# Moving a flag check and a rare second gather round in a graph layer: DVE looks later, POOL adds the rows itself

## The chip, the cores and the metric

The kernel runs on one core of a Trainium2 chip. The metric is device time in microseconds (us) of one execution. Engines are called PE (TensorE), DVE (VectorE), ACT (ScalarE), POOL (GpSimd) and SP (SyncE, which only issues transfers); each has its own instruction stream, and they meet through semaphores. The part of an engine that reads its instructions, waits for semaphores and handles registers and branches is called its sequencer.

## The reference

A graph layer is followed by a mixture of experts; the change touches only the gathering of neighbours in the graph layer. With 8192 rows of 256 channels:

```python
xn = layernorm(x)
Ab = adj > 0                                  # 8192 x 8192, each entry set with chance 0.000244
keep = Ab & (cumsum(Ab, axis=1) <= 64)
cnt = keep.sum(axis=1, keepdims=True)
nb_mean = (keep @ xn) / maximum(cnt, 1.0)
xj = leaky_relu(nb_mean @ W_nb.T + b_nb)
xi = leaky_relu(xn @ W_line.T + b_line)
x = x + xi + where(cnt > 0, xj, 0)
x = x + moe(layernorm(x))                     # 64 experts, 8 per row, and a shared one
```

A row has about two neighbours. Only a row with more than eight needs a further round.

## The kernel before

The program has three stages: the layer norm of x, written to DRAM as `xn_d`; a token stage over 64 tiles of 128 rows (up to about 1400 us); and an expert stage over 64 experts, which the change leaves alone.

In the token stage every engine runs the same step loop (`run_steps`, L31): step i works on tile i and, for later parts of the work, on tiles i-1 to i-4. The first 16 steps are written out, then a loop of 8 steps an iteration runs (`Fori`, L39), and the last steps are written out again. Two buffers of adjacency, signs and gathered rows alternate.

What one tile goes through:

- SP loads its 128 x 8192 int32 rows of adjacency (`adj_load`, L366). ACT turns them into signs in bf16 (`sign`, L578 to L584), with the row sums. It waits for `nbr_ready` of two tiles back, since the signs share a buffer.
- DVE counts (`find`, L801): L806 to L811 give the count and `full`, and the search L815 (`max_index`) finds the places of the first eight neighbours in 8200 columns.
- PE sums `full` over the rows (`count_full`, L1128), DVE turns that into integers (`flag_full`, L819): `flags` says for how many rows of the tile more than 8, 16, ... neighbours exist.
- POOL gathers (L491 to L510): eight indirect transfers, one for each place, from `xn_d` into `near`. A place without a neighbour leaves the zeros that ACT wrote there (`zero_near`, L572). Then POOL waits for the flags, loads the first one into a register, and branches. L510 signals `flag_loaded`, which lets DVE overwrite the flags.
- At the end of the same step DVE does `find_more` (L852): wait, load the flag (L857), branch (L858). If it is set, `one_more` (L826) strikes the places found (`match_replace`, L831), clears `more` (L832), searches again (L837), signals POOL, which sends eight gathers into `more`, and DVE adds the eight parts one after another to `near` (L847). Behind that, L871 writes `mean_diag`, a diagonal matrix of 1/count, and signals `nbr_ready`. Then follow the rest of a root and `normalize` (L975) of tile i-2, on which PE's L1198 waits.
- PE, one step later: transposes (L1148), 16 products of `near` with `mean_diag` (L1153; each is several entries in the trace), which both sum the eight parts and divide; then ACT copies the sums (L607), PE projects (L1162, L1165), and so on. Near the end of PE's step, L1198 transposes the normalized rows of tile i-2, ACT copies them (L644), and L1204 and L1216 multiply them.

DVE's own step is `step` at L996: `find`, `row_max` with `flag_full`, `graph_layer_and_route` (with L901, which waits for ACT's exp, L594), `gate_hidden`, `add_shared`, `find_more`, `normalize`. ACT's exp stands behind the sign of the next tile in ACT's order.

The expert stage adds its results with indirect transfers from on-chip memory to DRAM with an add (L550).

Of the kernel before, what the change touches and what calls it, by code (L numbers as in the profile page):

```python
# [45 lines left out]
def apart(eng):  # L46

    eng.nop(nofuse=True)
# [17 lines left out]
def graph_moe_kernel(nc, x, adj, w_nb_t, b_nb, w_line_t, b_line, gate_t, gate_b,  # L66
# [41 lines left out]
    with ctx:  # L108
# [46 lines left out]
        near = tsb("near", [P, 2, NBR, D])  # L155
        more = tsb("more", [P, NBR, D])
        idx = [tsb(f"idx{s}", [P, NBR], u32) for s in range(2)]
# [4 lines left out]
        full = tsb("full", [P, ROUNDS], bf16)  # L162
        flags = tsb("flags", [1, ROUNDS], i32)
        count = tsb("count", [P, 1])
# [101 lines left out]
        flag_ready = sem("flag_ready")  # L266
        flag_loaded = sem("flag_loaded")
        nbr_ready = sem("nbr_ready")
        near_in = [[sem(f"near_in{s}_{k}") for k in range(NBR)] for s in range(2)]
        more_in = [sem(f"more_in{k}") for k in range(NBR)]  # L270
# [179 lines left out]
        def _(pool):  # L450
# [25 lines left out]

            def gather(out_ap, idx_ap, signal):

                pool.indirect_dma_start(out=out_ap, out_offset=None, in_=xn_d,  # L479
                                        in_offset=bass.IndirectOffsetOnAxis(idx_ap, 0),  # L480
                                        bounds_check=T - 1, oob_is_err=False).then_inc(signal, 16)

            def gather_more():
                pool.reg_add(rounds, rounds, 1)
                done = pool.snap(rounds, min_val=1, max_val=NT * ROUNDS)
                pool.wait_ge(more_idx, done)
                apart(pool)
                for k in range(NBR):
                    gather(more[:, k, :], idx_more[:, k:k + 1], more_in[k])

            def step(i, valid):  # L491
                if valid(0):
                    pool.wait_ge(idx_ready, i.n + 1)
# [6 lines left out]
                    apart(pool)  # L500
                    some = pool.value_load(flags[0:1, 0:1], min_val=0, max_val=P)
                    with pool.If(some > 0):
                        gather_more()
                        again = pool.value_load(flags[0:1, 1:2], min_val=0, max_val=P)
                        with pool.If(again > 0):
                            with pool.Fori(1, ROUNDS) as r:
                                again = pool.value_load(flags[0:1, bass.ds(r, 1)], min_val=0, max_val=P)
                                with pool.If(again > 0):
                                    gather_more()
                    pool.nop().then_inc(flag_loaded, 1)  # L510

# [48 lines left out]
        def _(act):  # L560
# [158 lines left out]
        def _(dve):  # L719
# [77 lines left out]
            dve.reg_mov(rounds, 0)  # L797
            MORE = 12
            COUNT = 4

            def find(i):  # L801
# [12 lines left out]
                apart(dve)  # L814
                dve.max_index(idx[s][:, :], ones8[:, :], sign_sb[:, s, :]).then_inc(idx_ready, 1)  # L815
                link.wait()
                link.did(dve.reciprocal(inv_cnt[:, :], cnt1[:, :]))

            def flag_full(i):  # L819

                dve.wait_ge(full_summed, i.n + 1)
                if i.at_least(1):
                    dve.wait_ge(flag_loaded, i.n)
                dve.tensor_copy(flags[:, :], ps_full).then_inc(flag_ready, 1)

            def one_more(i):  # L826

                s = i.slot(2)
                link = Chain(dve, more_link, MORE * dve.snap(rounds, min_val=0, max_val=NT * ROUNDS))

                link.did(dve.match_replace(sign_sb[:, s, :], ones8[:, :], sign_sb[:, s, :], 0.0))  # L831
# [18 lines left out]
                assert link.n == MORE, link.n  # L850

            def find_more(i):  # L852

                s = i.slot(2)
                dve.wait_ge(flag_ready, i.n + 1)
                apart(dve)
                some = dve.value_load(flags[0:1, 0:1], min_val=0, max_val=P)  # L857
                with dve.If(some > 0):  # L858
                    dve.wait_ge(idx_ready, i.n + 1)
                    apart(dve)  # L860
                    one_more(i)
                    again = dve.value_load(flags[0:1, 1:2], min_val=0, max_val=P)
                    with dve.If(again > 0):
                        with dve.Fori(1, ROUNDS) as r:
                            again = dve.value_load(flags[0:1, bass.ds(r, 1)], min_val=0, max_val=P)
                            with dve.If(again > 0):
                                one_more(i)
                dve.wait_ge(count_link, COUNT * (i.n + 1))
# [127 lines left out]
            def step(i, valid):  # L996
                if valid(0):
                    find(i)
                if valid(3):
                    row_max(i.back(3), i if valid(0) else None, lambda: flag_full(i) if valid(0) else None)  # L1000
# [12 lines left out]
                if valid(0):  # L1013
                    find_more(i)
                if valid(2):
# [107 lines left out]
        def _(pe):  # L1123
# [14 lines left out]
            def step(i, valid):  # L1138
                if valid(1):
# [202 lines left out]
```

## Time and profile before

| What | Value |
|---|---|
| Median of three runs | 2630.38 us (2625.58 to 2630.57) |
| The profiled execution | 2631.45 us, of which its span is 2629.7 us |
| PE busy | 2172.3 us, 83% of the span |
| DVE busy | 1946.7 us, 74% |
| ACT busy | 1458.4 us, 55% |
| POOL busy | 1263.5 us, 48% |
| Chain of work that ended last | PE 73%, issue 10%, ACT 5%, DVE 4%, DMA 4% |

Busy shares are means over two very different halves. In the token stage DVE is the busiest engine by time (88 of 100 us from 1030 to 1130, say); in the expert stage PE is. A share does not tell which engine sets the pace: for that, the waits of an ordinary tile and those of the few flagged tiles are read apart. In the notation of the profile PEld is PE's weight load, DVEq and POOLq are sequencers, and "issue" is time in which an engine waited for nothing that the profile shows.

### The profile page before, as it was taken

The page shows a single profiled execution, that of the slowest core. Times are in us where ns is not written, and L with a number is a line of the kernel's source. Part 1 is how long each engine was busy: PE and PEld are TensorE (multiplying, and loading weights), DVE is VectorE, ACT ScalarE, POOL GpSimd, SP SyncE. Part 2 cuts the span into 40 slices and gives each one's busy share as a digit, 9 for nine tenths or more (in the row PEclk, how much of TensorE's full clock was granted, in tenths as well). Part 3 has the DMA queues.
Part 4 walks back from the last instruction along what each step waited for, and adds up shares of the span by engine and source line. Part 5 has one row for each costly group of instructions (what it writes and reads, how often), then busy time and mean ns, then how long its engine had stood idle before and what let it go on. Part 6 is the DMA issues. An engine that isn't in the chain of part 4 may idle for free.

```text
span 2629.7 us, 40356 instructions
## 1 busy us (share of the span) xinstructions
PE 2172.3 (83%) x11969; PEld 1713.5 (65%) x11969; DVE 1946.7 (74%) x4442; ACT 1458.4 (55%) x1859; POOL 1263.5 (48%) x1065
## 2 busy tenths in 40 slices
PE   0388848888488758887886899999999999999997
PEld 0255525555355435555553788888888888888886
DVE  6588878888788879888883676676676666666763
ACT  6466635666365536565651555555555555555553
POOL 0344434343334334444341366566666565565664
PEclk9899979999799979999997999999999999999999
DMA  8867636767376547676632566666666666666663
GB/s 349 343 264 283 256 149 239 280 256 271 128 288 247 224 164 291 244 290 247 258 137 69 156 151 164 154 150 165 154 152 156 156 156 155 154 158 155 150 163 38
DMA packets 209640, 523.58 MB, mean 199 GB/s; under 512 B 50851, under 2 KB 152674, under 8 KB 199127
## 3 DMA queue, kind: packets, MB, share of 16 engines
q1 hardware_dynamic: 110854, 408.14, 41.4%
q0 software_dynamic: 74880, 92.55, 19.0%
q10 hardware_dynamic: 23632, 19.95, 2.3%
q8 instruction: 85, 1.39, 0.2%
q14 instruction: 189, 1.54, 0.2%
HBM read 510.74 MB, written 63.06 MB: 218 GB/s over the span
## 4 chain that ended last, share of the span: by engine, by line
PE 73%; issue 10%; ACT 5%; DVE 4%; DMA 4%; ACTq 3%; POOL 1%; DVEq 0%; POOLq 0%; SPq 0%
PE bank L1248 14%; PE bank L1250 13%; PE bank L1249 13%; PE bank L1216 10%; PE bank L1153 8%; PE bank L1165 4%; PE bank L1162 2%; PE bank L1283 2%; PE bank L1204 1%; PE bank L1182 1%; ACT sums_t L607 1%; DMA near<-xn_d,idx 1%; ACTq L626 1%; ACTq L630 1%; DVE idx_more L837 1%
## 5 line engine op out<-in xcount | busy, mean ns | idle before, releaser
L479 POOL DMA_INDIRECT near<-xn_d,idx x512 | 513.4, 1003 | 780.9 <-DVE idx L815 573.3
L815 DVE FIND_INDEX8 idx<-ones,sign_sb 128x8 uint32<-128x8200 bf16 x64 | 556.3, 8692 | 0.0
L530 POOL DMA_INDIRECT gathered<-rows_d,slot_ids x256 | 288.3, 1126 | 414.9 <-DVE slot_ids L1052 312.1
L550 POOL DMA_INDIRECT out<-y_sb,add_ids x256 | 434.3, 1697 | 105.7 <-issue 84.6
L582 ACT ACTIVATE sign_sb<-adj_sb,minus_half 128x8192 bf16<-128x8192 int32 x64 | 455.2, 7112 | 22.7 <-DMA adj_sb<-in_adj 22.7
L1248 PE MATMUL bank<-slots_high,w_high 128*128 128x512 f32 x1024 | 405.9, 396 | 6.0 <-issue 2.8
L1250 PE MATMUL bank<-slots_high,w_low 128*128 128x512 f32 x1024 | 399.9, 391 | 0.0
L1249 PE MATMUL bank<-slots_low,w_high 128*128 128x512 f32 x1024 | 399.3, 390 | 0.0
L663 ACT ACTIVATE silu<-bank 128x512 f32<-128x512 f32 x256 | 151.9, 593 | 444.0 <-PE bank L1250 444.0
L1071 DVE TENSOR_TENSOR eh_sb<-silu,bank 128x512 f32<-128x512 f32 x256 | 175.1, 685 | 250.6 <-ACT silu L663 250.6
L1065 DVE TENSOR_TENSOR w_low<-w_sb,w_high 128x1024 fp32r<-128x1024 f32 x192 | 234.3, 1221 | 90.0 <-ACT w_high L683 89.3
L1248 PE MATMUL bank<-w_high,eh_high 128*128 128x256 f32 x1024 | 295.2, 288 | 2.9 <-issue 2.8
L1216 PE MATMUL bank<-ws_sb,xf_t 128*128 128x512 f32 x512 | 297.2, 735 | 0.0
L1249 PE MATMUL bank<-w_low,eh_high 128*128 128x256 f32 x1024 | 289.9, 283 | 0.0
L1250 PE MATMUL bank<-w_high,eh_low 128*128 128x256 f32 x1024 | 289.6, 283 | 0.0
L1153 PE MATMUL bank<-mean_diag,near 128*128 128x128 f32 x2048 | 248.2, 280 | 14.1 <-DMA near<-xn_d,idx 14.1
L1153 PEld LDWEIGHTS bank<-mean_diag,near 128*128 128x128 f32 x2048 | 240.9, 196 | 16.0 <-DMA near<-xn_d,idx 16.0
L1248 PEld LDWEIGHTS bank<-slots_high,w_high 128*128 128x128 f32 x1024 | 192.8, 188 | 45.6 <-issue 4.0
L1250 PEld LDWEIGHTS bank<-slots_high,w_low 128*128 128x128 f32 x1024 | 192.5, 188 | 41.3
L1249 PEld LDWEIGHTS bank<-slots_low,w_high 128*128 128x128 f32 x1024 | 192.9, 188 | 37.8
L1216 PEld LDWEIGHTS bank<-ws_sb,xf_t 128*128 128x128 f32 x512 | 113.6, 232 | 131.2 <-issue 129.8
L1248 PEld LDWEIGHTS bank<-w_high,eh_high 128*128 128x128 f32 x1024 | 196.3, 192 | 3.7 <-issue 3.2
(141 smaller groups left out, 3654.1 us busy)
## 6 DMA issues: line engine op xcount, KB each, us to landing
adj_sb<-in_adj SPq DMA_DIRECT2D x64, 4096.0 KB
w_sb<-in_w SPq DMA_DIRECT2D x192, 512.0 KB, 4.1
rows_d<-row ACTq DMA_DIRECT2D x64, 160.0 KB
sign_sb<-in_x SPq DMA_DIRECT2D x8, 1024.0 KB, 8.1
xn_d<-adj_sb SPq DMA_DIRECT2D x8, 1024.0 KB, 8.0
x_sb<-in_x SPq DMA_DIRECT2D x64, 128.0 KB, 2.2
xn_sb<-xn_d SPq DMA_DIRECT2D x64, 128.0 KB, 2.5
near<-xn_d,idx POOLq DMA_INDIRECT x512, 2.7
```

Source lines behind the costliest of these rows:

```text
L479: pool.indirect_dma_start(out=out_ap, out_offset=None, in_=xn_d, in_offset=bass.IndirectOffsetOnAxis(idx_ap, 0), bounds_check=T - 1, oob_i ...
L530: pool.indirect_dma_start(out=gathered[s][:, q, :], out_offset=None, in_=rows_d, in_offset=bass.IndirectOffsetOnAxis(slot_ids[t.slot(4)][: ...
L550: pool.indirect_dma_start(out=out, out_offset=bass.IndirectOffsetOnAxis(add_ids[t.slot(4)][:, q:q + 1], 0), in_=y_sb[t.slot(2)][:, q, :], ...
L582: act.activation(sign_sb[:, i.slot(2), 0:T], adj_sb[:, i.slot(2), :], ACT.Sign, bias=minus_half[:, :], scale=1.0, accum_out=sign_sum[:, i. ...
L815: dve.max_index(idx[s][:, :], ones8[:, :], sign_sb[:, s, :]).then_inc(idx_ready, 1)
L1065: return dve.tensor_tensor(low, value, high.bitcast(fp32), ALU.subtract)
L1071: dve.tensor_tensor(eh_sb[j % 2][:, :], silu_sb[j % 2][:, :], pe_h3[j % 2][:, :], ALU.mult)\
L1153: last = pe.matmul(ps_sums[:, DC + h, :], lhsT=near[:, s, k, h * P:(h + 1) * P], rhs=mean_diag[:, :], start=(k == 0), stop=(k == NBR - 1))
L1216: last = pe.matmul(ps[:, :], lhsT=xf_t[:, h, :], rhs=w[:, h, :], start=(h == 0), stop=(h == DC - 1))
L1248: pe.matmul(ps, lhsT=lh, rhs=rh, start=start, stop=False)
L1249: pe.matmul(ps, lhsT=lh, rhs=rl, start=False, stop=False)
L1250: return pe.matmul(ps, lhsT=ll, rhs=rh, start=False, stop=stop)
```

## The change

`find_more` for tile t is taken out of the end of DVE's step t and put into step t+1, right behind the dispatch of that step's search. What came after it (`mean_diag`) stays at the end of the step as `means`. A new semaphore `sign_free` tells ACT when the signs of a tile may be overwritten, in place of `nbr_ready`. In a further round DVE no longer clears `more`, waits for its gathers, or adds: POOL gathers with an add straight into `near`, awaits the eight transfers itself, and signals `more_taken`. For every tile POOL signals `near_whole` when its flags have been dealt with; POOL does that at the head of its next step, ahead of the next tile's gathers, and PE waits for it before its near step. The flags get two buffers. `more` is gone, and so is `flag_loaded`.

The diff, cut to its core:

```diff
-            def gather_more():
+            pool.nop().then_inc(more_taken, 1)
+
+            def gather_more(t):
                 pool.reg_add(rounds, rounds, 1)
                 done = pool.snap(rounds, min_val=1, max_val=NT * ROUNDS)
                 pool.wait_ge(more_idx, done)
                 apart(pool)
                 for k in range(NBR):
-                    gather(more[:, k, :], idx_more[:, k:k + 1], more_in[k])
+                    gather(near[:, t.slot(2), k, :], idx_more[:, k:k + 1], more_in[k], ALU.add)
+                for k in range(NBR):
+                    pool.wait_ge(more_in[k], 16 * done)
+                apart(pool)
+                pool.nop().then_inc(more_taken, 1)

             def step(i, valid):
+                if valid(1):
+                    t = i.back(1)
+                    pool.wait_ge(flag_ready, t.n + 1)
+                    apart(pool)
+                    some = pool.value_load(flags[0:1, t.slot(2), 0:1], min_val=0, max_val=P)
+                    with pool.If(some > 0):
+                        for k in range(NBR):
+                            pool.wait_ge(near_in[t.slot(2)][k], 16 * (t.round(2) + 1))
+                        gather_more(t)
...
+                    pool.nop().then_inc(near_whole, 1)
                 if valid(0):
                     pool.wait_ge(idx_ready, i.n + 1)
                     pool.wait_ge(near_zeroed, i.n + 1)
                     apart(pool)
                     for k in range(NBR):
                         gather(near[:, i.slot(2), k, :], idx[i.slot(2)][:, k:k + 1], near_in[i.slot(2)][k])
-
-                    pool.wait_ge(flag_ready, i.n + 1)
...
-                    pool.nop().then_inc(flag_loaded, 1)
...
             def sign(i):
                 act.wait_ge(adj_in[i.slot(2)], 16 * (i.round(2) + 1))
                 if i.at_least(2):
-                    act.wait_ge(nbr_ready, i.n - 1)
+                    act.wait_ge(sign_free, i.n - 1)
...
             def one_more(i):
...
                 link.did(dve.match_replace(sign_sb[:, s, :], ones8[:, :], sign_sb[:, s, :], 0.0))
-                link.did(dve.memset(more[:, :, :], 0.0))
                 link.wait()
                 link.did(dve.memset(sign_sb[:, s, T:T + NBR], 1.0))
                 link.wait()
+                earlier = dve.snap(rounds, min_val=0, max_val=NT * ROUNDS)
+                dve.wait_ge(more_taken, earlier + 1)
                 apart(dve)
                 link.did(dve.max_index(idx_more[:, :], ones8[:, :], sign_sb[:, s, :]))
                 link.wait()
                 apart(dve)
                 dve.nop().then_inc(more_idx, 1)
                 dve.reg_add(rounds, rounds, 1)
-                done = dve.snap(rounds, min_val=1, max_val=NT * ROUNDS)
-                for k in range(NBR):
-                    dve.wait_ge(near_in[s][k], 16 * (i.round(2) + 1))
-                for k in range(NBR):
-                    dve.wait_ge(more_in[k], 16 * done)
-                    link.did(dve.tensor_add(near[:, s, 0, :], near[:, s, 0, :], more[:, k, :]))
-                    link.wait()
...
             def step(i, valid):
                 if valid(0):
                     find(i)
+                if valid(1):
+                    find_more(i.back(1))
+                if valid(0):
+                    take_inverse(i)
...
                 if valid(0):
-                    find_more(i)
+                    means(i)
...
                     pe.wait_ge(nbr_ready, t.n + 1)
+                    pe.wait_ge(near_whole, t.n + 1)
```

`find_more` ends with `dve.nop().then_inc(sign_free, 1)`. `flag_full` now waits for `near_whole` of two tiles back in place of `flag_loaded`, and `take_inverse` is the reciprocal of the count that stood at the end of `find`.

## Rows read from the trace of the kernel before

**Rows 1.** Who waited for whom: total us, times, longest us.

```profile
PE bank L1204 <- ACT xf_t L644: 117.3, 64, 2.6
PE bank L1198 <- DVE row L975: 92.3, 3, 33.2
PE bank L1153 <- DMA near<-xn_d,idx: 14.1, 9, 3.4
...
DVE inv_sum L901 <- ACT e_sb L594: 63.8, 47, 4.2
DVE mean_diag L871 <- issue: 57.6, 61, 1.6
```

**Rows 2.** Timeline of PE, ordinary tiles: start us, length us, line; near steps only.

```profile
583.50 3.74 PE L1153 MATMUL bank<-mean_diag,near 128*128 128x128 f32 x32
...
621.10 3.74 PE L1153 MATMUL bank<-mean_diag,near 128*128 128x128 f32 x32
```

**Rows 3.** Timeline of DVE and then ACT, end of one ordinary step and next search.

```profile
586.08 0.16 DVE L901 RECIPROCAL inv_sum<-e_sum 128x1 f32<-128x1 f32 x1 [0.95 <-ACT e_sb L594]
...
591.99 0.29 DVE L871 TENSOR_SCALAR mean_diag<-ident,inv_cnt 128x128 f32<-128x128 f32 x1 [1.02 <-issue]
...
593.87 8.69 DVE L815 FIND_INDEX8 idx<-ones,sign_sb 128x8 uint32<-128x8200 bf16 x1
...
596.49 7.11 ACT L582 ACTIVATE sign_sb<-adj_sb,minus_half 128x8192 bf16<-128x8192 int32 x1
```

**Rows 4.** DVE's search and sequencer waits, POOL's look and gathers, around 550 to 560.

```profile
557.09 8.69 DVE L815 FIND_INDEX8 idx<-ones,sign_sb 128x8 uint32<-128x8200 bf16 x1
...
L823 DVEq EVENT_SEMAPHORE  x1: 21/21/21, 560.2 to 560.2; - x1
...
L501 POOLq TENSOR_LOAD <-flags x1: 298/298/298, 549.3 to 549.3; - x1
...
L510 POOLq EVENT_SEMAPHORE  x1: 17/17/17, 550.3 to 550.3; - x1
...
555.03 0.99 POOL L479 DMA_INDIRECT near<-xn_d,idx  x1 [0.30 <-issue]
```

**Rows 5.** Timeline of DVE, then of POOL, then DVE's last add: flagged tile 13.

```profile
321.05 0.16 DVE L901 RECIPROCAL inv_sum<-e_sum 128x1 f32<-128x1 f32 x1 [0.43 <-ACT e_sb L594]
...
326.43 8.69 DVE L831 MATCH_REPLACE8 sign_sb<-ones,sign_sb 128x8200 bf16<-128x8200 bf16 x1
...
337.57 8.69 DVE L837 FIND_INDEX8 idx_more<-ones,sign_sb 128x8 uint32<-128x8200 bf16 x1
...
347.17 0.99 POOL L479 DMA_INDIRECT more<-xn_d,idx_more  x1 [16.88 <-DVEq L48]
...
357.91 1.00 POOL L479 DMA_INDIRECT more<-xn_d,idx_more  x1 [0.30 <-issue]
...
360.10 0.42 DVE L847 TENSOR_TENSOR near<-near,more 128x256 f32<-128x256 f32 x1 [0.89 <-DMA more<-xn_d,idx_more]
```

**Rows 6.** Timeline of PE: start of the near steps of tiles 13, 29, 40.

```profile
371.58 0.38 PE L1148 MATMUL bank<-ident,xn_sb 128*128 128x128 f32 x2
...
709.84 0.38 PE L1148 MATMUL bank<-ident,xn_sb 128*128 128x128 f32 x2
...
954.14 0.38 PE L1148 MATMUL bank<-ident,xn_sb 128*128 128x128 f32 x2
```

**Rows 7.** Timelines of DVE and PE in the steps of tiles 29 and 40.

```profile
661.26 0.16 DVE L901 RECIPROCAL inv_sum<-e_sum 128x1 f32<-128x1 f32 x1 [1.55 <-ACT e_sb L594]
...
663.59 3.89 PE L1153 MATMUL bank<-mean_diag,near 128*128 128x128 f32 x18 [2.58 <-DMA near<-xn_d,idx]
...
903.75 0.16 DVE L901 RECIPROCAL inv_sum<-e_sum 128x1 f32<-128x1 f32 x1
```

**Rows 8.** L550, transfers with add of the expert stage: ns shortest/median/longest, first and last start.

```profile
L550 POOL DMA_INDIRECT out<-y_sb,add_ids x256: 1541/1582/2706, 1494.4 to 2624.0; - x128
```

**Rows 9.** Busy us (entries) by engine in a stretch, then PE's granted clock, DMA share, GB/s.

```profile
117.60:122.00 4.40, 4.40 (x24) 4.28 (x24) 0.00 (x0) 0.00 (x0) 3.46 (x4) 0.63 0.06 6
```

More of the change, by code:

```diff
@@ L266, in graph_moe_kernel @@
         flag_ready = sem("flag_ready")
-        flag_loaded = sem("flag_loaded")
         nbr_ready = sem("nbr_ready")
+        sign_free = sem("sign_free")
+        near_whole = sem("near_whole")
+        more_taken = sem("more_taken")
         near_in = [[sem(f"near_in{s}_{k}") for k in range(NBR)] for s in range(2)]
@@ L475, in _, with gather @@
                 pool.wait_ge(ln_stored[s], 16 * (CHUNKS // LN_OUT))
-            def gather(out_ap, idx_ap, signal):
+            def gather(out_ap, idx_ap, signal, op=ALU.bypass):
                 pool.indirect_dma_start(out=out_ap, out_offset=None, in_=xn_d,
                                         in_offset=bass.IndirectOffsetOnAxis(idx_ap, 0),
-                                        bounds_check=T - 1, oob_is_err=False).then_inc(signal, 16)
-            def gather_more():
+                                        bounds_check=T - 1, oob_is_err=False, compute_op=op).then_inc(signal, 16)
+            pool.nop().then_inc(more_taken, 1)
+            def gather_more(t):
                 pool.reg_add(rounds, rounds, 1)
@@ L488, in gather_more @@
                 for k in range(NBR):
-                    gather(more[:, k, :], idx_more[:, k:k + 1], more_in[k])
-            def step(i, valid):
+                    gather(near[:, t.slot(2), k, :], idx_more[:, k:k + 1], more_in[k], ALU.add)
[3 more added lines that the diff above has]
+                pool.nop().then_inc(more_taken, 1)
+            def step(i, valid):
+                if valid(1):
[7 more added lines that the diff above has]
+                        gather_more(t)
+                        again = pool.value_load(flags[0:1, t.slot(2), 1:2], min_val=0, max_val=P)
+                        with pool.If(again > 0):
+                            with pool.Fori(1, ROUNDS) as r:
+                                again = pool.value_load(flags[0:1, t.slot(2), bass.ds(r, 1)], min_val=0, max_val=P)
+                                with pool.If(again > 0):
+                                    gather_more(t)
+                    pool.nop().then_inc(near_whole, 1)
                 if valid(0):
@@ L821, in flag_full @@
                 dve.wait_ge(full_summed, i.n + 1)
-                if i.at_least(1):
-                    dve.wait_ge(flag_loaded, i.n)
-                dve.tensor_copy(flags[:, :], ps_full).then_inc(flag_ready, 1)
+                if i.at_least(2):
+                    dve.wait_ge(near_whole, i.n - 1)
+                dve.tensor_copy(flags[:, i.slot(2), :], ps_full).then_inc(flag_ready, 1)
             def one_more(i):
@@ L829, in one_more @@
                 link = Chain(dve, more_link, MORE * dve.snap(rounds, min_val=0, max_val=NT * ROUNDS))
+                dve.wait_ge(idx_ready, i.n + 1)
+                apart(dve)
                 link.did(dve.match_replace(sign_sb[:, s, :], ones8[:, :], sign_sb[:, s, :], 0.0))
-                link.did(dve.memset(more[:, :, :], 0.0))
                 link.wait()
@@ L841, in one_more, with find_more, means @@
                 dve.reg_add(rounds, rounds, 1)
-                done = dve.snap(rounds, min_val=1, max_val=NT * ROUNDS)
-                for k in range(NBR):
-                    dve.wait_ge(near_in[s][k], 16 * (i.round(2) + 1))
-                for k in range(NBR):
-                    dve.wait_ge(more_in[k], 16 * done)
-                    link.did(dve.tensor_add(near[:, s, 0, :], near[:, s, 0, :], more[:, k, :]))
-                    link.wait()
-                apart(dve)
[L850 to L857, printed above, removed]
+                assert link.n == MORE, link.n
+            def find_more(t):
+                dve.wait_ge(flag_ready, t.n + 1)
+                apart(dve)
+                some = dve.value_load(flags[0:1, t.slot(2), 0:1], min_val=0, max_val=P)
                 with dve.If(some > 0):
[L859 to L862, printed above, removed]
+                    one_more(t)
+                    again = dve.value_load(flags[0:1, t.slot(2), 1:2], min_val=0, max_val=P)
                     with dve.If(again > 0):
                         with dve.Fori(1, ROUNDS) as r:
-                            again = dve.value_load(flags[0:1, bass.ds(r, 1)], min_val=0, max_val=P)
+                            again = dve.value_load(flags[0:1, t.slot(2), bass.ds(r, 1)], min_val=0, max_val=P)
                             with dve.If(again > 0):
-                                one_more(i)
+                                one_more(t)
+                dve.nop().then_inc(sign_free, 1)
+            def means(i):
                 dve.wait_ge(count_link, COUNT * (i.n + 1))
```

17 lines of the change are left out of this document (4 added, 13 removed).

## The prediction

> **What bounds the kernel now.** I read the trace in four views, in this order: who waits for whom, the timeline of one ordinary tile, the timeline of a flagged tile, and the prices of POOL's transfers.
>
> *Waits.* TensorE (PE) waits in every one of the 64 tiles, and nearly always for ScalarE (ACT): 117.3 us go to xf_t alone [rows 1]. It waits for VectorE (DVE) on a large scale in three tiles only, 92.3 us for the row of L975, up to 33.2 us each. DVE in turn waits for ACT's e_sb in 47 tiles (63.8 us), and 61 times for nothing but its own sequencer ahead of mean_diag (57.6 us in all): there it loads the flag into a register and branches. So the reader should see two different things: an ordinary tile in which PE and ACT pass work to and fro while DVE has slack, and three tiles in which everything waits for DVE.
>
> *An ordinary tile.* Two steps of PE's near matmuls lie 37.6 us apart, 18.8 us a tile [rows 2]. In DVE's step [rows 3] the reciprocal of L901 waited 0.95 us for ACT, mean_diag came 1.02 us late behind the flag load, and the next search began 7.79 us after L901. ACT's e_sb comes right behind its sign of 7.11 us, so DVE is pinned to ACT, and ACT to PE. What DVE saves behind L901 turns into a longer wait at the next L901.
>
> *A flagged tile.* Three tiles have a row with more than eight neighbours (three waits for L975 [rows 1]); here they are tiles 13, 29 and 40. In tile 13 [rows 5] DVE replaces the matches (326.43, 8.69 us), clears `more`, searches again (337.57), POOL sends eight gathers (347.17 to 357.91), DVE adds them one by one (the last at 360.10), and PE's next near step starts at 371.58 [rows 6].
>
> **The change, part by part.**
>
> *The flag look moves behind the dispatch of the next search.* It removes DVE's bubble: of the 1.02 us, some 0.1 us of waits stays, so 0.94 us. The look now runs beside a search of 8.69 us. That needs a sequencer that goes on while its engine searches. Rows 4 show one: DVE's wait of L823 passed at 560.2, inside the search that began at 557.09 and ended at 565.8. POOL's L501 and L510, a load and a no-op with a signal, stand at 549.3 and 550.3 while gathers went on being processed until 556. So sign_free should rise some 1.2 us into the search, and near_whole as early as the signal of L510 did. ACT's sign starts later than that in the ordinary tile: at 596.49, 2.6 us after the search at 593.87 [rows 3]. Cover for the 0.94 us: none needed, it is a saving; but by the paragraph above it ends in L901's wait. Value: 0 us a tile, between 0 and -0.94.
>
> *PE's new wait for near_whole* in ordinary tiles: set about 1 us after POOL's look began, long before the eighth gather lands, which PE awaits anyway. Behind it on PE stand the near matmuls and all that follows; the wait itself is one more instruction of PE's sequencer, ahead of a stretch in which eight long matmuls are still queued: 0, at most 0.05 us x 64 = 3 us.
>
> *Gathers come earlier.* With DVE's search up to 0.94 us earlier, so are POOL's gathers. PE lost 14.1 us in nine waits for them [rows 1], some of that at the start, where the first adjacency load binds, and 2.58 us [rows 7] in the step that then stalls for tile 29 anyway. I take 3 us back; bounds 0 and 11.
>
> *A flagged tile anew.* Its second search now stands behind the search of the next tile, S. Start of that search: L901 plus 7.79 less 0.94 = 6.85 us. Tile 13: 321.05 + 6.85 = 327.9. Tile 29: 661.26 + 6.85 = 668.1, but mean_diag waits for the sums of the step before, which end at 663.59 + 3.89 = 667.5, and from mean_diag to the search it is 1.88 us [rows 3]: 669.4. Tile 40: 903.75 + 6.85 = 910.6, less the bubble of the step before: 909.7 [rows 5, 7]. From S:
> search 8.69, match replace 8.69, second search 8.69, with 0.1 and 0.5 us between them (the memset of `more`, 1.76 us, is gone; the 0.5 is an estimate for a tiny memset and three links): 26.7. From its end to POOL's first gather 0.9 (337.57 + 8.69 = 346.26 to 347.17). Seven gathers at 0.99 + 0.30 us [rows 4]: 9.1. From the last issue until it has landed 2.2 (357.91 to 360.10). POOL's second flag look and the signal 1.0 (549.3 to 550.3). Sum 39.9 us, with added gathers at the price of plain ones. That gives PE's near step for the flagged tile at 367.8, 709.3 and 949.6. Before: 371.58, 709.84, 954.14 [rows 6]. So -3.8, -0.5, -4.5 = -8.8 us.
>
> *What an added gather costs.* Before has none from DRAM to on-chip memory. The nearest rows are plain gathers (0.99 us) on one side and L550's transfers with add on the other, 1.58 us in the median [rows 8], though these scatter and go the other way. I take L550's price, since the add is what is new and the number of rows is the same: +0.58 x 8 = 4.6 us a flagged tile, 13.9 us for three. Ends: 0, and twice that if the landing is slower as well. In tile 13 the eight gathers took 10.74 us between first and last, 1.6 more than 7 x 1.30 us; that may recur or not, up to +5 us for three.
>
> *TensorE's clock.* PE's stall stays as long as it was, but moves. Before, PE woke in L1198 and the slow phase fell on L1198 to L1216, ahead of the points 371.58, 709.84 and 954.14; now PE wakes in the near matmuls. In a stretch where the granted clock was 0.63, so partly at the lower of its two levels, 24 of them took 4.40 us [rows 9], 183 ns each; at full clock 32 take 3.74, 117 ns each [rows 2]. PE had stood idle before that stretch too. 32 x 66 ns = 2.1 us, with the steps around them some 2.6 us, for three tiles +7.8 us (0 to 9).
>
> *After the stall.* POOL sends the next tile's gathers behind the added ones, from W + 0.8 to W + 11 us (W is PE's new start); PE wants them 18.8 us after W. DVE no longer waits for the gathers, only for the sums of W. Nobody else is late: 0.
>
> Removed and off the path: 24 adds of DVE and three memsets, hidden by the same wait for gathers.
>
> *Sum:* -8.8 + 13.9 + 7.8 - 3 = +9.9 us. The profiled execution took 2631.45 us, which is 1.07 us over the median of 2630.38; on the median 2640 us.
>
> **The rivals.**
>
> *Plain price.* Added gathers cost what plain ones do: -8.8 + 7.8 - 3 = -4 us, 2626 us (2619 to 2633). For it: a gather's 0.99 us is the same whether many or few rows are found. Against: L550. Not slower than before.
>
> *DVE bounds the ordinary tile after all.* Then the 61 bubbles of 0.94 us are worth 57 us: 2573 us. For it: DVE's own step is nearly as long as PE's. Against: rows 1, where PE's waits name ACT.
>
> *The look does not overtake the search.* sign_free rises only when the search is over, and ACT's sign, with exp behind it, comes behind each search: search 8.69, sign and exp 7.5 (7.11 and some 0.4), 6.85 us from L901 to the next search and 0.3 us of links make 23.3 us a tile in place of 18.8: +4.5 x 61 = +275 us, 2905 us. It begins to bite as soon as the signal rises later than 2.6 us into the search (593.87 to 596.49). Against: rows 4. The Trainium skill (TensorE: Matmul & The Clock Gate, section Architectural detail: the array is 16× 32×32, not 1× 128×128) says that VectorE's queue is strictly first in, first out; if that held for the signal as well, this rival would be the forecast. Rows 4 speak against it: waits, loads and signals do not stand in the engine's queue behind the search.
>
> *Dearer still.* The added transfers also land later, and POOL loses 1.6 us in each: +8 to +25 us on the forecast, 2648 to 2665 us.
>
> **How the numbers follow.** Chances: forecast 0.51 (2633 to 2647), plain price 0.28, DVE-bound 0.06, look behind search 0.05, dearer 0.10. The range takes the forecast's own, nearly all of the plain price and the lower part of the dearer one: 2618 to 2652 us, with about 2 in 10 left out. A measurement here tells some 0.2%, 5.3 us, from no change. Faster than 2625.1: 0.06 from the DVE-bound case and 0.12 of the plain one, 0.18. Within 0.2%: 0.16 of the plain case and 0.14 of the forecast, 0.30. Slower: the rest, 0.52.
>
> **What would show it.** Step by step in the profile after: mean_diag without idle ahead of it, and L901's wait grown by about 0.9 us; near steps of PE still 37.6 us for two; sign_free about 1 us into a search; three stalls of PE, now ahead of L1148 rather than L1198, some 31 to 37 us long; the added gathers at 1.5 to 1.6 us each; L1153 at about 180 ns a matmul right behind the stalls. Wrong would be: two near steps in under 36.5 us (then DVE was in the loop), sign starting only when a search ends, a gather with add at 1.0 us, or a fourth place where PE waits for near_whole.

## The result, and the profile after

The changed kernel takes 2673.17 us (median of four runs, 2670.89 to 2675.48) against 2630.48 us before: ratio 1.0166, 95% interval 1.0148 to 1.0183, so 42.7 us slower. The forecast was 2640 us, the range ended at 2652 us. The sign was right, the size was not.

PE's near step of tile 63 starts at 1388.86 us in the trace before and at 1431.51 us in the one after, 42.65 us later; from there to the end of the span it is 1240.8 us in both. So all of the loss lies in the token stage.

Who waited for whom, changed kernel (total us, times, longest us); compare [rows 1]:

```profile
DVE inv_sum L909 <- ACT e_sb L604: 156.1, 57, 5.9
...
PE bank L1217 <- ACT xf_t L654: 127.2, 64, 2.7
PE bank L1161 <- POOLq L514: 101.4, 3, 34.9
ACT sign_sb L592 <- DVEq L873: 84.3, 7, 23.6
...
PE bank L1175 <- ACT sums_t L617: 64.6, 64, 4.9
...
DVE idx L825 <- issue: 23.7, 6, 5.9
...
PE bank L1166 <- DMA near<-xn_d,idx: 8.2, 5, 3.2
```

Much is as forecast: the idle time of DVE's sequencer ahead of mean_diag (57.6 us before) is gone and went into the wait for exp (63.8 to 156.1 us, which is more than that), three waits for near_whole took the place of the three for the row of L975, gathers are awaited less. Two lines were not forecast. ACT's sign waits for sign_free seven times, in four ordinary tiles besides the three flagged ones; and DVE stood idle ahead of its search for 23.7 us, waiting for nothing that the profile shows. Before, that second line does not exist, and PE waited less for sums_t:

```profile
PE bank L1162 <- ACT sums_t L607: 50.0, 64, 6.4
```

The place is tile 24, where DVE's loop of eight steps jumps back. Timeline of the changed kernel there (start us, length us, then idle time ahead and its cause): DVE, ACT, PE.

```profile
554.24 0.41 DVE L983 TENSOR_SCALAR row<-x,mv,rstd 128x256 f32<-128x256 f32 x1
557.25 0.15 DVE L816 TENSOR_SCALAR count<-sign_sum 128x1 f32<-128x1 f32 x1 [2.60 <-issue]
...
563.40 0.09 DVE L825 MATCH_VALUE_LOAD idx<-ones,sign_sb 128x8 bf16 x1 [5.74 <-issue]
563.48 8.69 DVE L825 FIND_INDEX8 idx<-ones,sign_sb 128x8 uint32<-128x8200 bf16 x1
...
564.50 7.12 ACT L592 ACTIVATE sign_sb<-adj_sb,minus_half 128x8192 bf16<-128x8192 int32 x1 [3.74 <-DVEq L873]
...
574.10 2.07 PE L1175 MATMUL bank<-bias_sb,ones_row 1*128 1x512 f32 x2 [4.76 <-ACT sums_t L617]
```

The jump costs 2.60 us, and the kernel before has that too. New is the gap of 5.74 us four instructions of work later, ahead of the search. Sign starts 3.74 us late behind it, PE waits 4.76 us for sums_t in place of 0.69, and the step of PE takes 26.9 us. The same gap stands at 761.5, 921.4 and 1116.5 us, in tiles 32, 40 and 48: wherever the loop jumps back.

The wait itself is little more than half of the loss. PE comes out of it at a lower clock (PE's timeline, an ordinary tile of the kernel before and this one, then the stretch behind the wait: busy us of PE, PEld, DVE, ACT, POOL with entries, PE's granted clock, DMA share, GB/s):

```profile
588.98 1.13 PE L1165 MATMUL bank<-w_line_sb,sums_t 128*128 128x256 f32 x4
...
576.10 2.08 PE L1178 MATMUL bank<-w_line_sb,sums_t 128*128 128x256 f32 x4
```

```profile
574.00:578.00 4.00, 3.90 (x7) 2.04 (x8) 3.80 (x21) 0.05 (x1) 3.08 (x4) 0.50 0.23 61
```

The same four matmuls take 1.13 us before and 2.08 us here. The granted clock of 0.50 is the lower of its two levels, after PE had waited 4.76 us; from L1175 to the end of L1178 that makes some 2.8 us, beside 4.1 us of added waiting.

The jump before:

```profile
556.64 0.15 DVE L806 TENSOR_SCALAR count<-sign_sum 128x1 f32<-128x1 f32 x1 [2.77 <-issue]
```

There the search follows 0.45 us after this row [rows 4].

### The profile page after: what moved, and what is told of

Its sections match the earlier page's. It is cut to its first block, busy times and chain, and to the rows that moved or that the text cites. A ratio compares the mean times of both kernels' runs of the same rounds, so it can differ in the third digit from the quotient of the medians.

```text
span 2672.3 us, 40429 instructions
## 1 busy us (share of the span) xinstructions
PE 2189.8 (82%) x11969; PEld 1723.3 (64%) x11969; DVE 1927.3 (72%) x4415; ACT 1458.5 (55%) x1859; POOL 1286.5 (48%) x1065
## 4 chain that ended last, share of the span: by engine, by line
PE 69%; issue 12%; ACT 5%; DVE 5%; DMA 4%; ACTq 3%; POOL 1%; DVEq 0%; POOLq 0%; SPq 0%
PE bank L1261 14%; PE bank L1263 13%; PE bank L1262 13%; PE bank L1229 8%; PE bank L1166 7%; PE bank L1178 4%; PE bank L1175 2%; PE bank L1296 2%; DMA near<-xn_d,idx 1%; ACT sign_sb L592 1%; PE bank L1195 1%; ACT sums_t L617 1%; PE bank L1217 1%; ACTq L640 1%; POOL near L480 1%
## 5 line engine op out<-in xcount | busy, mean ns | idle before, releaser
L540 POOL DMA_INDIRECT gathered<-rows_d,slot_ids x256 | 294.8, 1152 | 405.8 <-DVE slot_ids L1064 270.7
```

The source lines that it names most:

```text
L540: pool.indirect_dma_start(out=gathered[s][:, q, :], out_offset=None, in_=rows_d, in_offset=bass.IndirectOffsetOnAxis(slot_ids[t.slot(4)][: ...
```

## The experiments

*Theory A*: DVE's sequencer had run out of loaded instructions; code comes in pieces, a piece begins seven instructions behind the loop's head, and its fetch is what DVE waits for. Then the loss hangs on where the code lies, and not on what the change does. *Theory B*: the changed order of work (a look and a branch behind the first search after a jump) makes the gap, wherever the code lies.

### Moving the code

Five kernels differ from the changed one or from the one before only in some signals to an unused semaphore (fillers), which DVE issues while it waits for the first adjacency rows (64, 125 or 32 of them in the changed kernel, 78 or 81 in the one before; in the trace the 64 take from 48.1 to 54.0 us, so some 0.09 us each where 0.06 was expected):

```diff
+            for _ in range(64):
+                dve.nop().then_inc(filler, 1)
             rounds = dve.alloc_register("dve_more_rounds")
```

> The changed kernel with 64 signals to an otherwise unused semaphore (about 60 ns each) ahead of DVE's token stage, while DVE waits for the first adjacency rows anyway; they only move the code of the loop by 64 instructions. Theory A (DVE's sequencer ran out of loaded instructions: a piece of code that has to be fetched begins seven instructions behind the loop's head): the idle time of 5.7 us ahead of the search's L825 in the four tiles 24, 32, 40, 48 is gone, PE's waits of 4.7 us at L1175 in those steps fall back to 0.7 us, and the time falls by about 4 x 7.5 us to 2643 us (2637 to 2650). Theory B (it is the order of the work, a look and a branch right behind the first search after the jump, or the earlier adjacency traffic): four gaps of 5.7 us stay and the time stays at 2673 us (2668 to 2678).

> The same with 125 signals, which is three instructions less than one piece of 128 by theory A's count: the piece would then begin right behind the search's dispatch and ahead of the flag look that ends in sign_free. Theory A: the search in tiles 24, 32, 40, 48 is on time, and sign_free comes some 5.7 us later instead. If it is sign_free's lateness that costs PE its time, sign is late by 3 to 4 us as in the changed kernel and the time stays near 2670 us (2662 to 2676); if it is the late search (row maximum and exp behind it), the time falls to 2643 us (2637 to 2652). Theory B: as in the changed kernel, 2673 us with the gap ahead of the search.

> The kernel before, with 78 signals ahead of DVE's token stage, so that the loop's head has the place in its piece of code that it has in the changed kernel. Nothing of the change is in it. Theory A: a second gap of some 5.7 us appears ahead of the search L815 in tiles 24, 32, 40, 48, with sign on time (it does not wait for the search there). If the late search alone is what costs, the time rises by 4 x 4 to 4 x 7 us to 2646 to 2658 us; if the gap costs only through sign_free, it stays within 5 us of 2630 us. Theory B: no new gap, 2630 us.

> The kernel before with 81 signals in place of 78, since with 78 the gap stood three instructions later than meant, behind the dispatch of the search, where it hid under the search. Theory A: now the gap of some 5.7 us stands ahead of the search L815 in tiles 24, 32, 40, 48, as in the changed kernel, while sign does not depend on DVE's look. If the late search costs by itself, the time rises by four times 3 to 7 us, to 2643 to 2658 us; if the late search costs only together with sign_free, it stays at 2630 us (2625 to 2636). Theory B (the order of the changed kernel makes the gap): no gap and 2630 us.

> The changed kernel with 64 signals ahead of DVE's token stage once more. Its profiled run took 2640 us and the others 2649 to 2655 us, so it is open whether the change without the gap costs 10 us (the prediction's sum) or some 20 us. Prediction's sum: 2640 to 2645 us against 2630 us before. Something else in ordinary tiles that one profiled run did not have: 2650 us or more again, and a profiled run whose ordinary pairs of steps are above 37.6 us.

> The same with 32 signals, so that the piece of code begins neither at the loop's head nor at the look; everything else as in the changed kernel. Theory A: no gap ahead of the search, and the time of the version with 64 signals (2640 to 2652 us), 20 to 33 us under the changed kernel. If 64 was a lucky place and the order of work makes the gap in general: a gap again, 2665 us or more.

Measured, with the length of three of PE's steps (near step to near step, from PE's timeline) in which the jump falls; the fourth holds a flagged tile's stall too:

| Kernel | Steps 23, 31, 47 (us) | Near step of tile 63 at | Median us | Ratio to before |
|---|---|---|---|---|
| before | 18.1, 19.9, 19.9 | 1388.9 | 2630.5 | |
| before, 78 signals | 19.8, 18.4, 19.9 | 1392.4 | 2629.6 | 1.0000 (0.9982 to 1.0018) |
| before, 81 signals | 27.6, 27.4, 27.6 | 1416.2 | 2657.0 | 1.0109 (1.0081 to 1.0136) |
| changed | 26.9, 26.7, 27.0 | 1431.5 | 2673.2 | 1.0166 (1.0148 to 1.0183) |
| changed, 125 signals | 24.5, 25.1, 24.2 | 1419.1 | 2660.3 | 1.0102 (1.0063 to 1.0140) |
| changed, 64 signals | 20.3, 19.8, 20.1 | 1400.0 | 2652.1 | 1.0086 (1.0057 to 1.0116) |
| the same again | 18.1, 19.8, 21.4 | 1419.7 | 2651.3 | 1.0062 (1.0038 to 1.0086) |
| changed, 32 signals | 19.8, 18.2, 19.8 | 1399.1 | 2642.8 | 1.0040 (1.0026 to 1.0053) |

The kernel before with 81 signals has the gap, in DVE's timeline at the jump:

```profile
558.46 0.15 DVE L809 TENSOR_SCALAR count<-sign_sum 128x1 f32<-128x1 f32 x1 [2.85 <-issue]
...
564.02 0.09 DVE L818 MATCH_VALUE_LOAD idx<-ones,sign_sb 128x8 bf16 x1 [5.15 <-issue]
564.10 8.69 DVE L818 FIND_INDEX8 idx<-ones,sign_sb 128x8 uint32<-128x8200 bf16 x1
```

With 78 signals, three fewer, the same jump looks like this:

```profile
563.00 0.15 DVE L809 TENSOR_SCALAR count<-sign_sum 128x1 f32<-128x1 f32 x1 [2.69 <-issue]
...
563.37 0.09 DVE L818 MATCH_VALUE_LOAD idx<-ones,sign_sb 128x8 bf16 x1
563.45 8.69 DVE L818 FIND_INDEX8 idx<-ones,sign_sb 128x8 uint32<-128x8200 bf16 x1
```

The sequencer's gap, 5.1 to 5.9 us by its own records, is still there, but three instructions later, behind the dispatch of the search, where DVE has 8.69 us of work. It costs nothing. (The search begins at 563.45; the sequencer's next register instruction of L63 has this row.)

```profile
L63 DVEq ALU_OP  x1: 40/40/40, 569.2 to 569.2; - x1
```

With 32 signals in the changed kernel, as with 64, the search is on time at all four jumps:

```profile
559.45 0.15 DVE L819 TENSOR_SCALAR count<-sign_sum 128x1 f32<-128x1 f32 x1 [2.81 <-issue]
...
559.82 0.09 DVE L828 MATCH_VALUE_LOAD idx<-ones,sign_sb 128x8 bf16 x1
```

Theory A stands and B falls: the kernel before, with no line of the change in it, loses 24 us by three fillers more (by the near step of tile 63; 27 us by the medians), and the changed kernel gets 30 us back by 32 fillers. That 125 fillers move the gap on by three instructions, and that 32 or 64 do not leave it in place, says that a piece holds 128.

The trace shows the fetch as well. In the changed kernel the DMA's queue q14, which brings instructions in packets of 8 KB, moved nothing from 557 to 561.5 us, and one packet right behind; DVE's sequencer went on at 563.3 us (DMA view of 561.5 to 562: packets, MB, share; then the sequencer's rows of L48 from 557 to 564):

```profile
q14 instruction: 1, 0.01, 3.9%
```

```profile
L48 DVEq EVENT_SEMAPHORE  x2: 21/21/21, 563.3 to 563.6; - x2
```

In the four gaps of this kernel and the four of the one with 81 signals, the packet takes 0.31 us, starts 6.9 to 7.5 us after the branch, and DVE goes on 1.7 to 1.8 us after that start. So what is long is the time until the packet moves, not the packet. The kernel before has such a packet too, here in 560.4 to 561 us, when its search had been running since 557.09:

```profile
q14 instruction: 1, 0.01, 3.2%
```

The version with 125 signals parts the two ways in which the gap hurts. Its search is on time and only sign_free is late (timeline of DVE's search and ACT's sign, then the row of DVE's signal: ns shortest/median/longest, first and last start):

```profile
559.12 8.69 DVE L828 FIND_INDEX8 idx<-ones,sign_sb 128x8 uint32<-128x8200 bf16 x1
...
565.79 7.12 ACT L593 ACTIVATE sign_sb<-adj_sb,minus_half 128x8192 bf16<-128x8192 int32 x1 [5.61 <-DVEq L876]
```

```profile
L876 DVEq EVENT_SEMAPHORE  x1: 21/21/21, 565.7 to 565.7; - x1
```

It loses 5 us a jump, so its time lies between the two that were expected, and in the kernel before, with 78 signals, a gap at that place is free. So the late search alone costs about 8 us a jump (before, 81 signals), a late sign_free alone about 5 us, and both together no more than the larger. The 64-signal version came out at 2651 to 2652 us, and not at 2643; in the profile of its second run two steps right behind jumps (tiles 24 and 32) took 27.4 and 27.0 us. There PE waited 3.76 and 2.67 us for first-round gathers that landed late, and then ran at the lower clock, as behind the gap (PE's timeline, then the stretch):

```profile
593.12 4.21 PE L1169 MATMUL bank<-mean_diag,near 128*128 128x128 f32 x18 [3.76 <-DMA near<-xn_d,idx]
```

```profile
593.00:606.00 13.00, 11.51 (x35) 7.95 (x35) 10.39 (x21) 1.95 (x4) 4.20 (x5) 0.50 0.50 182
```

A wait of this kind, 3.02 us in a step of 26.1 us behind the first jump, also stands in the version with the look at the step's end (below), so it is not bound to this place of the code; what sets it off stays open.

### Is the fetch slow because of the adjacency load?

In the changed kernel, the gap lies in a stretch in which the DMA engines are full. Two stretches (busy us of PE, PEld, DVE, ACT, POOL with entries, then PE's granted clock, DMA share, GB/s), and then the DMA view of the second, instruction queue (packets, MB, share):

```profile
550.00:554.00 4.00, 3.31 (x19) 2.29 (x18) 3.83 (x23) 0.60 (x1) 3.09 (x4) 1.00 0.30 97
557.00:563.00 6.00, 4.02 (x20) 2.92 (x19) 0.41 (x4) 2.18 (x2) 0.00 (x0) 1.00 1.13 422
```

```profile
q14 instruction: 1, 0.01, 0.3%
```

One packet of 0.01 MB was fetched there, the one at 561.5 us, in a stretch that moved 422 GB/s, most of it adjacency.

The next kernel is the changed one with one more wait on SP:

```diff
                 if i.at_least(2):
                     sp.wait_ge(sign_done, i.n - 1)
+                    sp.wait_ge(idx_ready, i.n - 1)
```

> The changed kernel, its code where it was, with one more wait on SP: the adjacency load of a tile starts only when the search of the tile two back has ended, so that no adjacency rows move while DVE jumps back and starts the next search (in the changed kernel the DMA engines are full during the gap). If the second gap is as long as it is because the fetch stands behind that load, it shrinks from 5.7 us to the 2.8 us of the first one or less in tiles 24, 32, 40, 48. If the fetch takes that long in any case, the gap stays between 5.1 and 5.9 us. The time of the whole is no measure here, as loads start later in every tile: 2640 to 2720 us.

DVE at the first jump:

```profile
554.15 0.15 DVE L817 TENSOR_SCALAR count<-sign_sum 128x1 f32<-128x1 f32 x1 [5.21 <-issue]
...
557.05 0.09 DVE L826 MATCH_VALUE_LOAD idx<-ones,sign_sb 128x8 bf16 x1 [2.49 <-issue]
```

The second gap fell to 2.0 to 2.7 us at the four jumps. The first rose to 3.2 to 5.7 us: the load was not kept clear of the jump as meant, its tail now lies over the jump itself. The two stretches show it (columns as above):

```profile
548.70:554.00 5.30, 3.70 (x20) 2.52 (x18) 0.24 (x1) 2.52 (x4) 1.79 (x2) 1.00 0.89 322
554.20:557.00 2.80, 1.94 (x9) 1.38 (x10) 0.36 (x4) 0.81 (x2) 0.00 (x0) 1.00 0.09 25
```

At the other three jumps the first stretch has a DMA share of 0.61 to 0.93 and the second of 0.02 to 0.13, where the changed kernel has 0.33 (554.4 to 557.1 us) and 1.13. So, in this kernel, each of the two fetches is short without the load and long under it. The time, 2647.5 us (ratio 1.0075, 1.0046 to 1.0104), is under that of the changed kernel although every load starts later.

### The price of the add, and the ordinary tiles

The version with 64 signals, with the further round gathered without the add; then both kernels without flagged tiles (in these three neighbours beyond eight are left out or overwrite others):

```diff
-                    gather(near[:, t.slot(2), k, :], idx_more[:, k:k + 1], more_in[k], ALU.add)
+                    gather(near[:, t.slot(2), k, :], idx_more[:, k:k + 1], more_in[k])
```

```diff
-            pool.iota(too_many[:, :], ..., base=2 * NBR - T, ...)
+            pool.iota(too_many[:, :], ..., base=T, ...)
```

> The changed kernel with 64 signals ahead of DVE's token stage, in which the gathers of further rounds overwrite rows of the first round in place of adding to them (the sum over more than eight neighbours is left out). By the prediction's term for the add, 8 x 0.58 us in each of three tiles: 13.9 us less than the 2652 us (2640 in the profiled run) of the same kernel with the add, about 2638 us (2626 in a profiled run), with gathers of 1.00 us in place of 1.56 us and PE's three waits for near_whole 4 to 5 us shorter each. If the add's time was hidden (by the landing or by POOL's wait for its eight transfers): within 5 us of the kernel with the add.

> The kernel before with a limit that no row exceeds, so that no tile is flagged and no further round is gathered (neighbours beyond eight are left out). From the rows of before, each of the three flagged tiles costs one step of some 51.6 us in place of 18.8: 3 x 33 = 99 us less, 2531 us (2525 to 2540). It is the base for the next run.

> The changed kernel with 64 signals and with the limit of the run before (no tile flagged, neighbours beyond eight left out): what the change does to ordinary tiles alone. The prediction's steps give 0 us here, less 3 us for earlier gathers: equal to the kernel before without flags within 5 us. If ordinary tiles lose (a later sign_free, near_whole, ACT's order), 8 to 15 us more than it, and the flagged tiles cost only the rest.

Without the add: 2633.7 us, ratio 1.0005 (0.9986 to 1.0024), 18 us less than with it, where 13.9 were forecast; PE's three waits for near_whole are some 6 us shorter each (103.7 to 85.2 us in all), where 4 to 5 were expected. The costliest groups of POOL (busy us, mean ns) have the gathers of further rounds at 1562 ns in the changed kernel, and at 1002 ns without the add:

```profile
L480 POOL DMA_INDIRECT near<-xn_d,idx_more x24 | 37.5, 1562 | 86.6 <-DVEq L48 51.8 <-issue 34.8
```

```profile
L481 POOL DMA_INDIRECT near<-xn_d,idx_more x24 | 24.0, 1002 | 86.0 <-DVEq L48 78.0 <-issue 8.0
```

Without flagged tiles the kernel before takes 2532.8 us (ratio 0.9625, 0.9603 to 0.9648), so three flagged tiles cost 100 us there. The changed one with 64 signals takes 2544.1 us (0.9668, 0.9634 to 0.9702), where equality within 5 us was forecast; the 11 us more lie in the 8 to 15 us that were named for a loss in ordinary tiles. The intervals just overlap; in the one trace 9.8 us of PE's time are in two steps behind jumps (21.9 and 23.9 us) in which gathers landed late, as above. Away from jumps the steps are 17.95 and 19.65 us in both. Ordinary tiles lose nothing there; whether they lose something behind a jump is not settled.

### Two other places for the look

Both keep POOL's adds, near_whole and sign_free. In the first, `find_more(i)` stands behind normalize of the same step; in the second, right ahead of DVE's wait for exp (L909):

```diff
-                if valid(1):
-                    find_more(i.back(1))
...
                     normalize(i.back(2))
+                if valid(0):
+                    find_more(i)
```

```diff
-            def graph_layer_and_route(tg, tr, between):
+            def graph_layer_and_route(tg, tr, between, look):
...
+                look()
                 if tr:
                     r = Chain(dve, route_link, ROUTE * tr.n)
                     dve.wait_ge(exp_done, tr.n + 1)
```

> The changed kernel with the look (L862 to L873) moved to the end of the same tile's step, behind normalize; POOL's added gathers, near_whole and sign_free stay. By the working of the prediction: a flagged tile starts its match replace about 8.7 us earlier than in the changed kernel, as it no longer stands behind the next search, so PE's three waits for near_whole shrink from 33 to 35 us to some 25 us (22 to 28); normalize is ahead of it, so PE does not wait in the step before. Ordinary tiles: DVE again has a bubble of about 1 us, ahead of the next step's first count, hidden in the wait of L909. By theory A the loop's head lies elsewhere (24th of a piece), so the four gaps are gone too: 2673 - 30 - 3 x 8.7 = 2617 us (2607 to 2630). By theory B the gaps go as well, since the look no longer follows the first search, and the time is the same. If the added gathers cost more than their 0.58 us each, or the next tile's delayed search takes back what is won: 2635 us or more.

> The changed kernel with the look moved into the same tile's step, right ahead of the reciprocal of L909, where DVE waits for ACT's exp by 1 to 3 us in an ordinary tile. Its load and branch (about 1 us) then run under that wait. A flagged tile starts its match replace some 15 us earlier than in the changed kernel; what is left of DVE's step (6 us, with normalize of the tile two back) comes behind the second search but beside POOL's eight added gathers (13 us), so that near_whole is what PE waits for. The near step of a flagged tile then comes about 36 us after that of the tile ahead of it, in place of 54 us (51 us in the kernel before): 3 x 15 us less than before, 2585 us (2575 to 2605). If the look delays the ordinary tile as in the version with the look at the step's end: 2610 us or more. If PE's stall only moves to the row of normalize: 2615 to 2630 us.

The look at the step's end: 2653.5 us, ratio 1.0081 (1.0056 to 1.0105), where 2617 us was expected. The flagged tiles did get shorter (the step that ends in a flagged tile's near step took 46.3, 46.0 and 46.0 us, against 53 to 55 us in the versions without a gap), but ordinary steps grew: tiles 13 to 22 took 20.2 us each, against 19.4 us in the kernel before. The look now stands ahead of the search, and so ahead of the gathers, for which PE waited 17 us longer than in the changed kernel (25.2 against 8.2); that is part of the 36 us by which the expectation was missed, and the rest stays open. A flagged tile's stall is in two parts here, some 12 us for `full` of the next tile (three of the four waits of L1145; the fourth, of 20.4 us, is at the start) and 11 us for near_whole:

```profile
PE bank L1145 <- DVE full L817: 56.9, 4, 20.4
...
PE bank L1161 <- POOLq L514: 34.3, 3, 12.1
PE bank L1166 <- DMA near<-xn_d,idx: 25.2, 15, 3.2
```

The look under the wait for exp: 2612.0 us, ratio 0.9927 (0.9905 to 0.9950), faster than both kernels, where 2585 us was expected. The three steps took 43.2, 42.7 and 45.4 us, where 36 was expected. PE now waits first for DVE's mask, behind the two long instructions, and then for near_whole; POOL's last added gather started at 353.11 us, and PE's near step of that tile at 362.64 us, 9.5 us later; in the changed kernel it is 3.9 us (369.83 to 373.77). The added gathers land later here: the median from issue to landing is 8.3 us, with an adjacency load issued in the same stretch, against 2.7 us in the changed kernel, where none was (DMA views, first of this kernel, then of the changed one):

```profile
PE bank L1188 <- DVE mask L943: 43.4, 3, 17.2
...
PE bank L1162 <- POOLq L514: 24.0, 3, 8.4
```

```profile
353.11 1.56 POOL L480 DMA_INDIRECT near<-xn_d,idx_more  x1 [0.30 <-issue]
```

```profile
adj_sb<-in_adj SPq DMA_DIRECT2D x1, 4096.0 KB
...
near<-xn_d,idx_more POOLq DMA_INDIRECT x8, 8.3
```

```profile
near<-xn_d,idx_more POOLq DMA_INDIRECT x8, 2.7
```

## Why the prediction missed

*The step that failed* is the first one: "The flag look moves behind the dispatch of the next search ... Value: 0 us a tile, between 0 and -0.94", together with "Nobody else is late: 0". Both were read from ordinary tiles inside the loop. At the four jumps back the dispatch itself comes 5.7 us late in the changed kernel. That is worth some 32 us: 2673.2 us, less the 2641 us that the ratio 1.0040 of the version with 32 signals gives on 2630.5 us (20 to 26 us against the two runs with 64 signals). Of the 7 to 8 us a jump little more than half is waiting and the rest mostly the lower clock behind it. The sum had no term for where the code lies, and a change of DVE's program moves the code of its loop. The jump of 2.77 us could be read before, and so could the second packet of code behind it; what it costs where DVE has nothing left to do could not. Nor did the signs of being wrong that the prediction listed point at the jumps: PE waits for near_whole in three places only, added gathers take 1.56 us, and sign starts inside a search in ordinary tiles.

*The rest of the sum held in its main terms.* The version with 32 signals, which has no gap, is 10.5 us over before (6.8 to 14.0), and the sum said 9.9. The two runs with 64 signals, which have no gap either, are 22.6 and 16.3 us over by their ratios; what they lose besides is not settled, so the close agreement with 9.9 may be in part luck of the place. Term by term (the three below give +11.4, the sum has +12.9), by the length of the steps that end in a flagged tile's near step:

- Flagged path at the price of plain gathers, -8.8: 49.2, 49.7 and 49.4 us without the add, against 51.6, 51.4 and 54.4 before, -9.1 (tile by tile -2.4, -1.7 and -5.0, where -3.8, -0.5 and -4.5 were worked out).
- The add, +13.9: 54.9, 53.6 and 54.6 us with it, so +14.8. The price, 1.58 us by L550's row [rows 8], came out as 1.56.
- The slow phase behind the stall, +7.8: the steps that follow take 20.0, 21.0 and 20.2 us, against 17.8, 19.7 and 18.0 before, +5.7. In the changed kernel's flagged tiles the near matmuls took 5.99, 4.82 and 5.20 us against 3.74 [rows 2]; in the first of them, shown here, at a granted clock of 0.60, so partly at the lower of its two levels, after PE had stood idle for 34.87 us:

```profile
373.77 0.66 PE L1161 MATMUL bank<-ident,xn_sb 128*128 128x128 f32 x2 [34.87 <-POOLq L514]
374.23 5.99 PE L1166 MATMUL bank<-mean_diag,near 128*128 128x128 f32 x32
```

```profile
373.70:380.20 6.50, 6.42 (x34) 6.28 (x34) 0.00 (x0) 0.00 (x0) 4.20 (x5) 0.60 0.15 41
```

- Earlier gathers, -3: 14.1 to 8.2 us of PE's waits in the changed kernel, but 6.2, 10.5 and 14.9 us in the profiles of the versions without a gap. It is no steady gain.

The chain of tile 13 fits too: a first added gather at 355.5 us was worked out, the trace has 356.77; a near step at 372.4, the trace has 373.77. From the last added gather's start to the near step it is 3.9 us, where 3.2 were assumed.

*The rivals.* The plain price fell (1.56 us), DVE does not bound the ordinary tile (steps of 17.95 and 19.65 us as before), busy as it is (86.6 of the 100 us from 1030 to 1130 before). The dearer add fell: the added gathers of tile 13 start 1.87 us apart, and land 2.7 us after issue against 2.1 us in the kernel before, which is the price of the add and no more. That the look waits for the end of the search fell as well: L873 signals at 564.4 us, in a search that began at 563.48 us, so the strict order that the Trainium skill states for VectorE's queue (TensorE: Matmul & The Clock Gate, section Architectural detail: the array is 16× 32×32, not 1× 128×128) does not bind this signal: its row is one of the sequencer (DVEq), not of the engine behind that queue. But that rival's price rule, that it bites once the signal comes too late for ACT, shows at the jumps, by itself in the version with 125 signals (5 us each), by a cause that the rival did not name. The row of the changed kernel:

```profile
L873 DVEq EVENT_SEMAPHORE  x2: 21/21/21, 564.4 to 581.3; - x2
```

## What to carry to other kernels

Where an engine runs a long loop, read the tiles at which it jumps back by themselves, and before an edit is judged by its time, move the code by some fillers and time that too: here three fillers cost the old kernel 24 us, and 32 fillers gave the new one 30. Count a short stall of PE with the slower matmuls behind it. Let a jump fall so that the next fetch comes behind the dispatch of a long instruction, and let no other engine wait for a signal that stands behind it. A rare long detour is cheapest under a wait that is there anyway: the look under the wait for exp gave 2612 us.

## What the runs showed of the hardware that was not expected

A jump back on DVE showed two fetches in a row. The wait for the second one, at the end of a piece of 128 instructions, took 5.1 to 5.9 us while 4 MB of adjacency were on the way, and 2.0 to 2.7 us when that load was moved away; the packet itself took 0.31 us. The Trainium skill (Runtime: NRT & Kernel Launch, section Instruction fetch mechanics) says that a taken branch to code that is not loaded forces a fetch before the engine can go on; the gap of 2.5 to 3.1 us at each jump of the two kernels and their versions with signals agrees. It also says that instructions are refilled in blocks of 256 and that crossing a block is mostly hidden; here the place of the gap repeats after 128 instructions, and right behind a jump, under a large load, only work that DVE had been given before hid it. For this kernel the measurement decides.
